# Layer norms of a two-layer RWKV and mixture-of-experts kernel with tokens on the partitions

## The diff under test

A norm now centres a block by four matmuls in which the tile of x is the stationary operand and `cent` the moving one, so that the centred tokens stand on the partitions. ScalarE squares each tile with its accumulator, which gives the sum of each token in a column of `ln_rs`; the copy of the centred block and the sums by matmul are gone. VectorE scales the sums by 1/128 in the step that adds the epsilon, takes the same root, and multiplies the centred rows by it, out of PSUM into `xc`. TensorE turns the four tiles back by transposes, and ScalarE applies scale and shift. The route no longer turns h: ScalarE copies the normed rows in `xc` to `htok`, without scale and shift, and the copy behind the transposes of the expert blocks (`turned`) applies them. The merging orders of all engines are other ones; the idle runs are 53 in place of 49.

```diff
--- before.py
+++ after.py
-NSET = 20
+NSET = 19
...
-IDLE, IDLE_RUN = 49, 3
+IDLE, IDLE_RUN = 53, 3
...
 ORDER = {
...
     "POOL":
-        "p16 g3 p g2 p5 g2 p g2 p g3 p2 g2 p g p2 g3 p2 g p g27 p16 g16 p8 g12 p8 g25",
+        "p21 g2 p2 g p4 g p g p4 g41 p16 g15 p8 g12 p8 g26",
...
     "PE":
-        "a2 m a2 b3 a2 b a3 b5 i14 a2 i3 a4 i2 a2 i4 a2 i a i a i5 a i15 b5 i b i2 b2 i t b t f2 t b s f b s2 f2 b t s2 "
+        "a2 m b2 a3 b a2 b4 i15 a4 i8 a3 i6 a i6 a i8 b4 i5 b3 i5 b t f2 t b s2 f2 t s f2 t s2 f2 s f s f s f s f s f s2 "
...
-        jcol = sb("jcol", [P, 1])
...
-        s_cx, s_sq, s_xc = per_batch("ln_centred"), per_batch("ln_squared"), per_batch("ln_centred_copied")
-        s_var, s_rsd, s_rs = per_batch("ln_var"), per_batch("ln_inverse"), per_batch("ln_inverse_spread")
+        s_cx, s_sq = per_batch("ln_centred"), per_batch("ln_squares_summed")
+        s_norm, s_back = per_batch("ln_normed"), per_batch("ln_turned_back")
...
-        s_logit, s_lev, s_hps, s_htok = sem("logits"), sem("logits_read"), sem("h_turned"), sem("h_turned_copied")
+        s_logit, s_lev, s_htok = sem("logits"), sem("logits_read"), sem("normed_rows_copied")
...
-            pool.memset(jcol[:], 1.0 / P).then_inc(s_set, 1)
...
@@ -584,12 +581,21 @@
 
             def layer_norm(l, b, blocks_):
 
+                half, L = l % 2, l // 2
                 for i in blocks_:
                     yield
                     act.wait_ge(s_cx[b], nth(l, i))
-                    act.activation(blk(sq[b], i), ln_bank(l, b, i), ACT.Square).then_inc(s_sq[b], 1)
-                    yield
-                    act.activation(blk(xc[b], i), ln_bank(l, b, i), ACT.Copy).then_inc(s_xc[b], 1)
+                    for n in range(TPB):
+                        part = slice(n * P, (n + 1) * P)
+                        last = act.activation(blk(sq[b], i)[:, part], ln_bank(l, b, i)[:, part], ACT.Square,
+                                              accum_out=ln_rs[:, b, 0, i, n:n + 1])
+                    last.then_inc(s_sq[b], 1)
+                for i in blocks_:
+                    yield
+                    act.wait_ge(s_mod, 4)
+                    act.wait_ge(s_back[b], nth(l, i))
+                    act.activation(h_blk(b, i), ln_bank(l, b, i), ACT.Identity, scale=one_c[:, L, half, b:b + 1],
+                                   bias=mod[:, L, 3 * half, b:b + 1]).then_inc(s_h[b], 1)
 
             def attn0(b):
                 A = A0[b]
@@ -634,15 +640,15 @@
 
             def route(g):
 
-                F, b, _ = GROUPS[g]
+                F, b, blocks_ = GROUPS[g]
                 nt = GT[g]
-                for k in range(nt // TPB):
-                    yield
-                    act.wait_ge(s_hps, B0[g] + k + 1)
+                for k, i in enumerate(blocks_):
+                    yield
+                    act.wait_ge(s_norm[b], nth(2 * F + 1, i))
                     if g:
                         act.wait_ge(s_put, 16 * TOPK * G0[g])
                     act.activation(htok[:, TPB * k:TPB * (k + 1), :, 0:P],
-                                   rest.rearrange("p (t n) -> p t n", n=P).unsqueeze(2).broadcast_to([P, TPB, TOPK, P]),
+                                   blk(xc[b], i).rearrange("p (t n) -> p t n", n=P).unsqueeze(2).broadcast_to([P, TPB, TOPK, P]),
                                    ACT.Copy).then_inc(s_htok, 1)
                 yield
                 act.wait_ge(s_gd, g + 1)
@@ -661,7 +667,9 @@
                             og = max(k for k in range(NG) if U0[k] <= gone)
                             act.wait_ge(s_p1, Q0[og] + in_unit(og, gone - U0[og])[-1] + 1)
                         width = P * len(qs)
-                        act.activation(xs[:, m % 2, 0:width], turn[:, 0:width], ACT.Copy).then_inc(s_xs, 1)
+                        F, b = GROUPS[g][0:2]
+                        act.activation(xs[:, m % 2, 0:width], turn[:, 0:width], ACT.Identity, scale=one_c[:, F, 1, b:b + 1],
+                                       bias=mod[:, F, 3, b:b + 1]).then_inc(s_xs, 1)
 
             def hidden():
                 for g in range(NG):
@@ -797,25 +805,18 @@
                     if (l, b) == (2, 1):
                         pe.wait_ge(s_xs, U0[NB])
                         pe.wait_ge(s_xup[1][BPB - 1], 2)
-                    pe.matmul(ln_bank(l, b, i), cent[:], x_blk(b, i), start=True, stop=True).then_inc(s_cx[b], 1)
+                    for n in range(TPB):
+                        part = slice(n * P, (n + 1) * P)
+                        last = pe.matmul(ln_bank(l, b, i)[:, part], x_blk(b, i)[:, part], cent[:], start=True, stop=True)
+                    last.then_inc(s_cx[b], 1)
                 for i in blocks_:
 
                     yield
-                    pe.wait_ge(s_set, 1)
-                    pe.wait_ge(s_sq[b], nth(l, i))
-                    pe.wait_ge(s_xc[b], nth(l, i))
+                    pe.wait_ge(s_norm[b], nth(l, i))
                     for n in range(TPB):
-                        last = pe.matmul(ln_bank(l, b, i)[:, n:n + 1], blk(sq[b], i)[:, n * P:(n + 1) * P],
-                                         jcol[:], start=True, stop=True)
-                    last.then_inc(s_var[b], 1)
-                for i in blocks_:
-
-                    yield
-                    pe.wait_ge(s_rsd[b], nth(l, i))
-                    for n in range(TPB):
-                        last = pe.transpose(ln_bank(l, b, i)[:, n * P:(n + 1) * P], ln_rs[:, b, 1, i, n:n + 1].broadcast_to([P, P]),
-                                            ident[:])
-                    last.then_inc(s_rs[b], 1)
+                        part = slice(n * P, (n + 1) * P)
+                        last = pe.transpose(ln_bank(l, b, i)[:, part], blk(xc[b], i)[:, part], ident[:])
+                    last.then_inc(s_back[b], 1)
 
             def attn0(b):
                 for n, at0 in enumerate((2 * P, P, 0)):
@@ -864,20 +865,9 @@
                                      start=True, stop=True)
                 last.then_inc(s_logit, 1)
 
-                for k in range(nt // TPB):
-                    yield
-                    if k == 0:
-                        pe.wait_ge(s_lev, g + 1)
-                    else:
-                        pe.wait_ge(s_htok, B0[g] + k)
-                    for n in range(TPB):
-                        at0 = 1 + (t0 + TPB * k + n) * P
-                        last = pe.transpose(rest[:, n * P:(n + 1) * P], H[:, b, at0:at0 + P], ident[:])
-                    last.then_inc(s_hps, 1)
-
                 yield
                 pe.wait_ge(s_taken, g + 1)
-                pe.wait_ge(s_htok, B0[g + 1])
+                pe.wait_ge(s_lev, g + 1)
                 pe.matmul(rest[:, 0:NE * nt], earlier[:], taken[:, 0, 0:NE * nt], start=True, stop=False)
                 pe.matmul(rest[:, 0:NE * nt], ones[:], taken[:, 2, 0:NE * nt], start=False, stop=True)
                 pe.matmul(rest[:, NE * nt:NE * nt + NE], ones[:], taken[:, 1, nt - 1:NE * nt:nt], start=True, stop=True,
@@ -1166,7 +1156,7 @@
                 dve.scalar_tensor_tensor(headcent[:], headones[:], -1.0 / HK, ident[:], ALU.mult, ALU.add).then_inc(s_headc, 1)
                 dve.tensor_scalar(headcol[:], headones[:, 0:P:HK], 1.0 / HK, None, ALU.mult).then_inc(s_headc, 1)
 
-            def inverse_root(v, y, w, parts):
+            def inverse_root(v, y, w):
 
 
                 link(dve.tensor_scalar(y.bitcast(I32), v.bitcast(I32), -0.5, ROOT_START, ALU.mult, ALU.add))
@@ -1175,26 +1165,22 @@
                     link(dve.tensor_tensor(w, w, y, ALU.mult))
                     if k < 2:
                         link(dve.scalar_tensor_tensor(y, w, 1.5, y, ALU.add, ALU.mult))
-                for yi, wi, done in parts:
-                    dve.scalar_tensor_tensor(yi, wi, 1.5, yi, ALU.add, ALU.mult).then_inc(done, 1)
 
             def layer_norm(l, b, blocks_):
-                half, L = l % 2, l // 2
+
                 yield
                 for i in blocks_:
-                    dve.wait_ge(s_var[b], nth(l, i))
-                    link(dve.tensor_scalar(ln_rs[:, b, 0, i, :], ln_bank(l, b, i)[:, 0:TPB], LN_EPS, None, ALU.add))
+                    dve.wait_ge(s_sq[b], nth(l, i))
+                    link(dve.tensor_scalar(ln_rs[:, b, 0, i, :], ln_rs[:, b, 0, i, :], 1.0 / P, LN_EPS, ALU.mult, ALU.add))
                 lo, hi = blocks_[0], blocks_[-1] + 1
                 v, y, w = [ln_rs[:, b, n, lo:hi, :].rearrange("p k t -> p (k t)") for n in range(3)]
-                inverse_root(v, y, w, [(ln_rs[:, b, 1, i, :], ln_rs[:, b, 2, i, :], s_rsd[b]) for i in blocks_])
+                inverse_root(v, y, w)
+                link(dve.scalar_tensor_tensor(y, w, 1.5, y, ALU.add, ALU.mult))
                 for i in blocks_:
                     yield
-                    dve.wait_ge(s_mod, 4)
-                    dve.wait_ge(s_xc[b], nth(l, i))
-                    dve.wait_ge(s_rs[b], nth(l, i))
```

(9 more changed lines are left out.)

## What the kernel has to compute

```python
def _layernorm(x, axis=-1, eps=1e-05):
    m = jnp.mean(x, axis=axis, keepdims=True)
    v = jnp.var(x, axis=axis, keepdims=True)
    return (x - m) / jnp.sqrt(v + eps)
...
    h = _layernorm(x, axis=-1) * (1 + ca) + sa
    x = x + ga * _L0_attn_ref(h, ...)
    h = _layernorm(x, axis=-1) * (1 + cb) + sb
    x = x + gb * _L0_ffn_ref(h, ...)      # 8 experts, top 2, gelu
...
    h = _layernorm(x, axis=-1) * (1 + ca) + sa
    x = x + ga * _L1_attn_ref(h, ...)
    h = _layernorm(x, axis=-1) * (1 + cb) + sb
    x = x + gb * _L1_ffn_ref(h, ...)      # 8 experts, top 2, silu
```

## Where the time went without the edit

| | |
|---|---|
| median of 3 runs | 499.97 us (499.59 to 500.09) |
| profiled execution, its own time | 501.52 us |
| its span | 499.7 us |
| granted clock of TensorE, mean of the span | 0.927 |
| busy: TensorE (PE) | 433.9 us, 87% |
| VectorE (DVE) | 272.6 us, 55% |
| ScalarE (ACT) | 215.2 us, 43% |
| GpSimd (POOL) | 176.1 us, 35% |

### Its profile

One profiled execution on the slowest core, in us unless ns is written; L12 is line 12 of the kernel. 1 busy time (PEld: TensorE's weight loads), 2 busy tenths in 40 slices (PEclk: granted clock), 3 DMA queues, 4 the chain that ended last, 5 costly groups with the idle time before them and its releaser, 6 DMA issues.

```text
span 499.7 us, 8496 instructions
## 1 busy us (share of the span) xinstructions
PE 433.9 (87%) x2747; PEld 348.5 (70%) x2747; DVE 272.6 (55%) x601; ACT 215.2 (43%) x486; POOL 176.1 (35%) x187
## 2 busy tenths in 40 slices
PE   5998998979998599999895889686999999998990
PEld 3737798779998498666662555323888878997990
DVE  1479679654000015626999587948978864710101
ACT  4155533128676256486521311252344434443550
POOL 4000005713777323023520000372343475277451
PEclk9988968999999599999998978798999999999995
DMA  7991002130565602372453800434245435355332
GB/s 266 417 386 62 1 0 83 56 103 22 148 186 163 170 26 74 106 202 80 144 138 89 331 0 1 139 116 129 78 129 156 151 126 163 93 157 170 109 100 63
DMA packets 45851, 64.14 MB, mean 128 GB/s; under 512 B 6574, under 2 KB 28324, under 8 KB 45424
## 3 DMA queue, kind: packets, MB, share of 16 engines
q1 hardware_dynamic: 40592, 55.11, 35.3%
q0 software_dynamic: 5216, 8.48, 5.1%
HBM read 46.41 MB, written 19.43 MB: 132 GB/s over the span
## 4 chain that ended last, share of the span: by engine, by line
PE 53%; DVE 20%; issue 10%; DMA 7%; POOL 6%; ACT 3%; POOLq 0%; SPq 0%; DVEq 0%; ACTq 0%
PE PP L939 14%; PE PP L966 13%; POOL xg_rows L550 6%; PE PP L1023 6%; DVE arena L1420 4%; PE PP L1044 3%; DMA xg<-xg_rows 3%; PE PP L800 3%; PE PP L904 2%; PE PP L808 2%; DVE arena L1425 2%; DVE arena L1417 2%; DMA xg_rows<-htok,row_of 2%; PE PP L963 2%; PE PP L816 1%
## 5 line engine op out<-in xcount | busy, mean ns | idle before, releaser
L563 POOL DMA_INDIRECT y_rows<-ys,xg x99 | 103.3, 1043 | 163.8 <-ACT ys L695 147.1
L550 POOL DMA_INDIRECT xg_rows<-htok,row_of x64 | 67.4, 1053 | 148.3 <-DVE row_of L1319 127.5
L966 PE MATMUL PP<-bank,hid 128*128 (+1 forms) x792 | 103.7, 277 | 2.0 <-ACT hid L681 1.1
L966 PEld LDWEIGHTS PP<-bank,hid 128*128 128x128 f32 x792 | 96.0, 192 | 6.0 <-issue 5.8
L939 PEld LDWEIGHTS PP<-xs,w_ring 128*128 128x128 f32 x472 | 57.3, 192 | 7.3 <-issue 7.2
L695 ACT ACTIVATE ys<-PP,xg 128x128 f32<-128x128 f32 x99 | 36.4, 373 | 59.7 <-PE PP L966 55.7
L939 PE MATMUL PP<-xs,w_ring 128*128 128x128 f32 x472 | 60.7, 276 | 0.5 <-ACT hid L684 0.5
L1349 DVE TENSOR_TENSOR arena<-arena 128x512 f32<-128x512 f32 x8 | 5.5, 689 | 84.4 <-DMA arena<-y_rows 84.3
L939 PEld LDWEIGHTS PP<-xs,bank 128*128 128x128 f32 x320 | 41.6, 206 | 7.7 <-issue 7.6
L939 PE MATMUL PP<-xs,bank 128*128 128x128 f32 x320 | 43.9, 291 | 3.4 <-issue 2.3
L913 PE MATMUL PP<-ident 128*128 128x128 f32 x294 | 41.5, 307 | 4.0 <-ACT arena L599 2.1
(11 more groups left out here) (193 smaller groups left out, 629.3 us busy)
## 6 DMA issues: line engine op xcount, KB each, us to landing
w_ring<-experts_dram SPq DMA_DIRECT2D x59, 256.0 KB
bank<-experts_dram SPq DMA_DIRECT2D x16, 512.0 KB, 12.3
xg<-xg_rows SPq DMA_DIRECT2D x21, 260.0 KB, 3.4
xg_rows<-arena SPq DMA_DIRECT2D x3, 1495.0 KB, 9.4
arena<-y_rows SPq DMA_DIRECT2D x8, 512.0 KB, 4.0
arena<-v_rows SPq DMA_DIRECT2D x8, 512.0 KB, 5.6
arena<-v_rows SPq DMA_DIRECT2D x16, 256.0 KB, 3.9
xg_rows<-arena SPq DMA_DIRECT2D x2, 975.0 KB, 15.0
```

The costliest lines, as they stand in the source:

```text
L550: pool.indirect_dma_start(xg_rows[g], bass.IndirectOffsetOnAxis(row_of[:, g, k, t:t + 1], 0), htok[:, t, k, :], None, bounds_check=NQ[g] * ...
L563: pool.indirect_dma_start(y_rows[g], bass.IndirectOffsetOnAxis(dest, 0), ys[:, n % YR, :], None, bounds_check=GT[g] * TOPK * P - 1, oob_is ...
L966: last = pe.matmul(second_bank(n), hid[:, n % HID, c * P:(c + 1) * P], w2[:, c * P:(c + 1) * P], start=(F == 1 and c == 0), stop=(c == NC ...
```

## On the chip

Faster: a run takes 4.6% less time than it did.

The kernel after took 481.25 us (median of 4 executions, 476.46 to 486.69) against 500.03 us (4 executions, 499.59 to 501.22). The ratio is 0.9543, with a 95% interval of 0.9502 to 0.9584; it leaves out the slower two of the four, and times 500.03 it is 477.2 us. In a later measurement it took 481.77 us (479.61 to 485.38) against 502.64 us, a ratio of 0.9616 (0.9531 to 0.9701). So the gain is 19 to 23 us where 13 was forecast.

The account below looks back on a forecast made before the run. The prediction saw two alternating limits: TensorE, busy 87% of the span, and chains of dependent steps between expert stretches. Gains of 4, 3, 5 and 3 us make 15, less 2 for misfits: 487 us, between 479 and 496.

Parts of the forecast that it names:

- TensorE in layer 1: Eight blocks' sums at 0.79 us and four turns of h at 0.44: 8 us on nearly full TensorE, 5 counted.
- The start: Before the first h: the first batch's sums (3.4 us) and a shorter way to h go, 4 us gained.
- The gap between the first two groups: Second group's puts go ahead of most first-group sends; of TensorE's 7.1 us wait for the load, 3 us come back.
- Ahead of the first route: Before the first route: the sums and part of VectorE's two steps go, 3 us gained.
- Misfits of the new order: Misfits of the new merging order give back 2 us of the 15 us gained.
- ScalarE: In each norm, four square pieces at 376 ns take 1.5 us, against 1.2 for square and copy; the accumulator may add.
- The slower way: Squares over 0.8 us delay norms by 2 us, expert activations queue, earlier puts delay sends: about 506 us; chance of slower 0.06.

## Afterwards

### Why the prediction was right in kind and too small

**The main cause.** TensorE lost work. The sums by matmul were 17.2 us of its busy time and the turning of h for the route 5.4 us, together 22.6 us; its whole busy time fell by 24.3 us (433.9 to 409.6) and the span by 23.3. With the sums alone put back into the new kernel TensorE was busy 19.1 us more, its time without work stayed (67.2 us against 66.8), and 15 to 18 us of the gain of 19 to 23 were lost. That the turns of h brought their part was not tested by itself.

**The steps that failed.** The forecast of 13 us was 10.3 us short of the profiled difference of 23.3. The kinds of gain were right; three terms were sized too small. The work taken off TensorE in layer 1, 8 us, was counted as 5 and gave 8.4. The wait of 7.1 us between the first two groups was counted as 3 and gave 6.2. The start was counted as 4 and gave 6.9, of which up to 2.3 are chance. The four turns of h in layer 0, 3.0 us of TensorE, stood in no term.

**TensorE in layer 1: forecast 8 us of work removed, counted as 5; measured 8.4** (14.9 us ahead at the second group's first expert block, 23.3 at the end). The prediction valued each of the eight blocks of sums at 0.79 us and each of the four turns at 0.44, prices at full clock, and then took off 3 us for slack of TensorE. In the kernel before they took 7.7 and 2.5 us, 10.2 together, because a part of them ran at half clock (0.97 us a block of sums). The discount was not wrong in kind, for TensorE's time without work grew by 4.4 us in this stretch; but its other work also became 2.5 us shorter, at a granted clock of 0.96 against 0.94. So 10.2 and 2.5, less 4.4, are the 8.3 us by which the stretch shrank. Why the waits grew and why the clock was higher, the runs do not show. Put back alone, the sums made the same stretch 10.4 us longer.

**The gap between the first two groups: forecast 3 us, measured 6.2** (8.8 ahead to 14.9), of which 5.4 are time without work. TensorE had waited 7.1 us for the load of the second group's rows, behind the last of its puts; 19 sends of the first group stood ahead of that put, now 5 do, and the wait is gone. The prediction counted less than half of it and gave no reason. With 17 sends ahead of it again in the new kernel, 12 to 16 us were lost, through an 11.5 us hole in which TensorE waited for expert weights, whose load stood behind the load of rows that waited for the puts. That is more than the old kernel's gap, so it is the price of a mismatch between two queues' orders. The order matters, but no run shows that the orders bring the gain without the norms: with the new orders and the old norms, whose own steps had to be placed anew, the kernel took 533.3 us against 501.2.

**The start: forecast 4 us, measured 6.9.** The sums' 3.41 us and the shorter way to the first h were there. In this trace the modulation products also took 2.58 us in place of 4.91, because the clock rose at 9.3 us and not at 21.0. In the trace with the sums put back, the same stream of TensorE up to there took 4.91 us for them again: up to 2.3 us of the 6.9 are chance, so the term itself was close. By the Trainium skill, "TensorE: Matmul & The Clock Gate", section "What's actually happening", the number of matmuls at the low clock is "run-variable" for one and the same kernel. These traces agree: over the same stream the first rise came at 19.0 us in one and at 9.3 to 10.3 us in four.

**Ahead of the first route: forecast 3 us, measured 3.9** (from 6.9 ahead to 10.8). Right. The 0.9 us above it are about what TensorE's transposes in the norm took less, 1.04 us in place of 1.97: these had run at half clock and now ran at full clock.

**Misfits of the new order: forecast 2 us given back, measured 2.0** (10.8 ahead at the first logits, 8.8 at the first expert block). TensorE was held by an idle run: VectorE had finished what the step behind the run waits for at 96.4 us, and the run of 6.25 us let it begin at 98.4. Four idle runs, 30.4 us together, stand on the chain of the new kernel. What fewer of them would bring was not run.

**ScalarE: forecast 1.5 us a block, above the 1.2 of square and copy; it was wrong to the good side.** The four squares with their accumulator reads start every 0.25 us, and a block takes 1.14 to 1.20 us from its first square to its last read. Square and copy overlapped too: with starts 0.48 to 0.49 us apart they had kept ScalarE busy for 1.08 us a block. The slower way (each square over 0.8 us) did not occur: a square took 0.28. Scale and shift cost more than a copy, but ScalarE's 18 us of added work did not keep the gain from coming.

**Luck.** The plain reading, the removed busy time of 22.6 us off the 500.0, would have given 477.4 us, and 477.2 was measured. That is closer than it deserves. The wait in the gap (5.4 us) and the shorter other work of TensorE (4.5 us) came on top; 6.4 us of new waits (2.0 ahead of the first expert block, 4.4 behind that of the second group) and 2.8 us of longer idle runs took nearly as much away.

**Left open:** what the new norms would bring in the old orders, which was not run.

### What to carry to other kernels

Where one engine is busy for most of the span and a change takes work off it without a new wait, start from that work's whole busy time in the profile, here 22.6 us for a gain of 19 to 23, at the price that its own rows show and not at its price at full clock. After a change, compare the busy time and the time without work of that engine: they tell removed work from a new wait. Here the sums put back added 19.1 us of busy time and 0.4 us without work, the late puts 2.9 us and 12.5 us. Do it by stretch as well, between points at which both kernels have done the same work, since a sum that stays can hide waits that went and waits that came; and count filler that only keeps the engine busy apart from work. When steps of one queue are placed anew, look at what stands behind them on the other queues: a load that waits at the head of a queue holds up the loads behind it, here long enough for an 11.5 us hole on TensorE.

### What the runs showed of the hardware

- ScalarE's square of 128x128 with accumulator took 278 ns and its accumulator read 211 ns (medians), but they overlap: in a row a pair starts every 0.25 us, as the gelu of 128x128 without an accumulator does (4 in 1.14 us). Four pairs took 1.14 to 1.20 us.
- ScalarE's Identity with scale and shift from tensors, 128x512 out of PSUM, took 778 and 794 ns; its copy of the same size took 592 and 599 ns. Over 16 + 21 of them the difference is some 7 us of ScalarE.
- On TensorE a matmul with one moving column costs nearly what one with 128 does: at full clock four of them took 0.79 us in these kernels, four with 128 columns 0.89 us, and four transposes of 128x128 0.44 us.
- The clock's first rise came at 9.3 to 10.3 us in four traces and at 19.0 us in a fifth with the same stream of TensorE up to about 15 us. In the fifth TensorE worked without a gap from 6.1 us on, all of it at half clock until then. In the four the clock fell again at 12.7 to 13.7 us.
